# A soft mixture of experts inside a four-layer model: experts and combination joined in one block, loads and norms moved earlier, one strided maximum

**Profiler page.** How to read it: one execution, slowest core, us unless ns; L and a number is a source line. 1 busy time by engine, 2 the same in 40 slices (tenths; PEclk the granted TensorE clock), 3 DMA queues, 4 the chain that set the end, 5 groups by cost and what they waited for, 6 DMA issues and landing times. The chain is left out here.

```text
span 6139.7 us, 67726 instructions
## 1 busy us (share of the span) xinstructions
PE 5197.4 (85%) x24307; PEld 3082.3 (50%) x24466; DVE 4052.5 (66%) x7089; ACT 2541.7 (41%) x4370; POOL 1340.8 (22%) x795
## 2 busy tenths in 40 slices
PE   5888888897788887897677699999799959999798
PEld 2343333443344445676566334343688824333687
DVE  5666666654566666776899555554676666665787
ACT  3554554552455552232233255545444424455222
POOL 1434344440133332232233100000000022222000
PEclk8999999999999998898788699999899979999899
DMA  1000000000000001114321232321100042341000
GB/s 52 4 4 4 4 4 4 1 1 5 25 4 8 7 1 52 57 74 137 132 78 48 62 72 42 73 39 35 47 1 1 1 83 53 66 76 35 27 1 28
DMA packets 144385, 221.98 MB, mean 36 GB/s; under 512 B 21410, under 2 KB 78196, under 8 KB 139700
## 3 DMA queue, kind: packets, MB, share of 16 engines
q1 hardware_dynamic: 144052, 217.65, 14.0%
HBM read 146.28 MB, written 71.30 MB: 35 GB/s over the span
## 5 line engine op out<-in xcount | busy, mean ns | idle before, releaser
L416 POOL TENSOR_TENSOR l0x_SU<-l0x_SU,l0x_PT 128x1024 f32<-128x1024 f32 x192 | 463.0, 2411 | 344.0 <-ACT l0x_PT L632 343.0
L1423 DVE TENSOR_REDUCE l2x_negm<-l2x_d 128x2 bf16<-128x1024 f32 x256 | 315.0, 1231 | 251.5 <-PE l2x_d L1178 245.1
L1423 DVE TENSOR_REDUCE l3x_negm<-l3x_d 128x2 bf16<-128x1024 f32 x256 | 311.6, 1229 | 169.7 <-PE l3x_d L1175 165.8
L632 ACT ACTIVATE l0x_PT<-l0x_a 128x512 f32<-128x512 f32 x512 | 279.8, 595 | 346.4 <-PE l0x_a L522 343.6
L1291 ACT ACTIVATE l2x_PT<-l2x_a 128x512 f32<-128x512 f32 x512 | 278.0, 595 | 300.5 <-PE l2x_a L1206 251.7
L799 DVE TENSOR_REDUCE l0x_mpart<-l0x_d 128x2 f32<-128x1024 f32 x256 | 305.9, 1218 | 144.9 <-PE l0x_d L492 141.2
L1291 ACT ACTIVATE l3x_PT<-l3x_a 128x512 f32<-128x512 f32 x512 | 278.0, 595 | 229.6 <-PE l3x_a L1206 144.3
L533 PE MATMUL l0x_o<-l0x_PT,l0x_V 128*64 128x512 f32 x1024 | 297.6, 661 | 8.5 <-ACT l0x_OS L638 8.4
L521 PE MATMUL l0x_a<-l0x_QA,l0x_KHI 128*128 128x512 f32 x512 | 243.5, 476 | 63.8 <-ACT l0x_PT L632 63.8
L2589 PE MATMUL l1c_o<-l1f_XS,l1c_CT 128*128 128x256 f32 x1024 | 272.1, 419 | 6.2 <-ACT l1c_CT L2556 6.2
L1088 POOL TENSOR_TENSOR l3x_DG<-ident_b,l3x_negm 128x256 bf16<-128x256 bf16 x256 | 157.1, 619 | 531.1 <-DVE l3x_negm L1423 280.7
(11 more groups left out here) (543 smaller groups left out, 13234.3 us busy)
## 6 DMA issues: line engine op xcount, KB each, us to landing
l1f_logits<-l1a_LR SPq DMA_DIRECT2D x128, 256.0 KB, 2.4
l1c_LG<-l1f_logits SPq DMA_DIRECT2D x32, 1024.0 KB, 4.8
l1b_EW<-in_L_expert_w SPq DMA_DIRECT2D x16, 1024.0 KB, 9.1
l2x_scr<-l2x_KN SPq DMA_DIRECT2D x16, 1024.0 KB, 4.3
l3x_scr<-l3x_KN SPq DMA_DIRECT2D x16, 1024.0 KB, 4.3
l2x_KD<-l2x_scr SPq DMA_DIRECT2D x96, 128.0 KB, 6.5
l2x_QD<-l2x_scr SPq DMA_DIRECT2D x96, 128.0 KB, 9.1
l3x_KD<-l3x_scr SPq DMA_DIRECT2D x96, 128.0 KB, 5.9
```

Source lines behind the costliest of these rows:

```text
L416: nc.gpsimd.tensor_tensor(total, so_far, PT[:, i % NPAIR, :, :], ALU.add).then_inc(s_su, 1)
L632: nc.scalar.activation(PT[:, i % NPAIR, e, :], A.slot(fill)[:, :], ACT.Exp).then_inc(A.emptied, 1)
L1423: nc.vector.tensor_reduce(dst[:, 2 * h:2 * h + 2, 0], out[:, :, :], AX.X, ALU.max, negate=True)\
```

**Starting point.**

| what | value |
|---|---|
| time, median of 3 runs | 6138.71 us (6134.18 to 6145.78) |
| the profiled execution's own time | 6141.79 us |
| its span in the trace | 6139.7 us |
| PE busy | 5197.4 us (85%) |
| DVE busy | 4052.5 us (66%) |
| ACT busy | 2541.7 us (41%) |
| POOL busy | 1340.8 us (22%) |
| bytes moved by DMA | 221.98 MB, 36 GB/s on average |

**Reference program.**

```python
logits = (jnp.einsum('tzd,ed->tze', x, phi_w) + phi_b).reshape(t, z, n, p)
D = jax.nn.softmax(logits, axis=3)            # over the 32 slots of an expert
C = jax.nn.softmax(logits, axis=2)            # over the 64 experts
X_tilde = jnp.einsum('tznp,tzd->npd', D, x)
X_tilde = jnp.clip(X_tilde, -33000.0, 65000.0)
mu = jnp.mean(X_tilde, axis=-1, keepdims=True)
var = jnp.mean(jnp.square(X_tilde - mu), axis=-1, keepdims=True)
X_tilde = (X_tilde - mu) * jax.lax.rsqrt(var + LN_EPS)
X_tilde = jnp.tanh(X_tilde)
Y_tilde = jnp.einsum('npd,ndH->npH', X_tilde, expert_w) + expert_b[:, None, :]
Y = jnp.einsum('tznp,npH->tzH', C, Y_tilde)
# the layer: x = x + tanh(g_ffn[1]) * Y of layernorm(x)
```

**Modification.**

- The second and third blocks become one block. TensorE still does all four turns of experts before the first combination; VectorE computes the softmax weights of the first two combination turns inside the last two expert turns, and SP fetches the logits of the first three between the expert weights.
- The expert weights of the first turn are fetched in round 1 of the first block, into memory that holds `phi` until it has been split.
- The slot norms of expert turns 0 and 1 are done in the first block's second half, one piece every second step; those of turns 2 and 3 are done in expert turns 0 and 1.
- In the first block, the token norm of a batch is spread over 7 steps a round ahead (that of batch 1 stays where it was), and ScalarE, not VectorE, makes the rounded copy `XH` of the turned tokens. `phi` is fetched in two transfers.
- Biases are loaded in wider transfers, issued by ScalarE, into two buffers.
- In the combination, the maximum over the experts is one reduction that reads each slot's 64 logits with a stride of 32 elements, in place of six halving steps. The sum stays a `fold`.

The removed expert block is the one printed above and is cut here.

```diff
@@ -2132,8 +2132,26 @@
         def keep(name, shape, dt=F32):
             return outer.enter_context(nc.sbuf_tensor("l1f_" + name, shape, dt))
 
+        def load_experts(sp, i, t):
+            sp.dma_start(EW[:, t, :, :], ew_rows[:, (i * T + t) * EC * DC:(i * T + t + 1) * EC * DC, :]).then_inc(s_ew[t], 16)
+
+        def clipped(ch, i):
+
+
+            for t in range(T):
+                ch.step(nc.vector.tensor_scalar(XS[:, i * T + t, :], XS[:, i * T + t, :], -33000.0, 65000.0, ALU.max, ALU.min))
+            ch.settle()
+
+        def slot_norm(ch, i, dst):
+            return [lambda: clipped(ch, i)] + layer_norm_pieces(nc, ch, lambda t: XS[:, i * T + t, :], dst, st)
+
         XS = keep("XS", [P, SC, D])
+        EW = keep("EW", [P, T, EC * DC, HO])
+        XZ = keep("XZ", [P, 2, T, D])
         st = statistics(nc, g, outer, "l1f_")
+        s_ew = [g.semaphore(f"l1f_experts{t}") for t in range(T)]
+        TURNS = SC // T
+        ew_rows = dr["L1_expert_w"].rearrange("n (c p) h -> p (n c) h", p=P)
         stored = nc.dram_tensor("l1f_logits", [B * T, P, SL], F32, kind="Internal").ap()
 
         with ExitStack() as ctx:
@@ -2150,7 +2168,8 @@
             N = ROUNDS * TILES
             TURN_AT = 3
             NG = QW // NP
-            phi, phi_h, phi_l = sb("phi", [P, DC, SL]), sb("phi_h", [P, DC, SL], F32R), sb("phi_l", [P, DC, SL], F32R)
+            phi = [EW[:, c, :, :].rearrange("p a h -> p (a h)") for c in range(DC)]
+            phi_h, phi_l = sb("phi_h", [P, DC, SL], F32R), sb("phi_l", [P, DC, SL], F32R)
...
@@ -2162,9 +2181,10 @@
             lbanks = [ctx.enter_context(nc.psum_tensor(f"l1a_l{i}", [P, QW], F32)) for i in range(3)]
             tbank = ctx.enter_context(nc.psum_tensor("l1a_t", [P, S], F32))
             acc = ctx.enter_context(nc.psum_tensor("l1a_acc", [P, 4, 512], F32))
-            s_brow, s_w, s_v, s_xn = sem("bias_row"), sem("weights"), sem("chain"), sem("xn")
+            s_brow, s_v, s_xn = sem("bias_row"), sem("chain"), sem("xn")
+            s_w = [sem(f"weights{c}") for c in range(DC)]
             s_parts, s_bias, s_phi, s_lo, s_set = sem("bias_parts"), sem("bias"), sem("phi_hi"), sem("phi_lo"), sem("constants")
-            s_tf, s_te = sem("columns_filled"), sem("columns_emptied")
+            s_tf, s_th, s_te = sem("columns_filled"), sem("columns_hi"), sem("columns_emptied")
             s_lg, s_lr = sem("logits"), sem("logit_rows")
             s_st = [sem(f"stored{i}") for i in range(ROWS)]
             s_sub, s_exp, s_sum, s_dw, s_use = sem("shifted"), sem("exp"), sem("sums"), sem("weights_d"), sem("used")
@@ -2189,13 +2209,18 @@
             @block.sync
             def _(sp):
                 sp.dma_start(brow[:, :], dr["L1_phi_b"].rearrange("(r n) -> r n", r=BR)).then_inc(s_brow, 16)
-                sp.dma_start(phi[:, :, :], dr["L1_phiT"].rearrange("(c p) n -> p c n", p=P)).then_inc(s_w, 16)
+                for c in range(DC):
+                    sp.dma_start(phi[c], dr["L1_phiT"].rearrange("(c p) n -> c p n", p=P)[c]).then_inc(s_w[c], 16)
                 sp.wait_ge(s_set, 3)
                 sp.wait_ge(s_parts, 3)
                 for k, row in enumerate((0, 32, 64)):
                     sp.dma_start(biasb[row:row + 1, :].rearrange("o (r n) -> o r n", r=BR), part[:, k, :]).then_inc(s_bias, 16)
                 for n in range(N):
                     _, b, _, t, q = parts_of(n)
+                    if n == TILES:
+                        sp.wait_ge(s_lo, DC)
+                        for slot in range(T):
+                            load_experts(sp, 0, slot)
                     sp.wait_ge(s_lr, n + 1)
                     sp.dma_start(stored[b * T + t, :, q * QW:(q + 1) * QW], LR[:, n % ROWS, :]).then_inc(s_st[n % ROWS], 16)
                 for i in range(ROWS):
@@ -2219,9 +2244,8 @@
                 ch = Chain(dve, s_v)
 
                 def turned(rnd, c):
-                    dve.wait_ge(s_tf, rnd * DC + c + 1)
+                    dve.wait_ge(s_th, rnd * DC + c + 1)
                     xh, xl = XH[:, rnd % 2, c, :], XL[:, rnd % 2, c, :]
-                    ch.link(nc.vector.tensor_copy(xh, tbank[:, :]))
                     nc.vector.tensor_tensor(xl, tbank[:, :], xh.bitcast(F32), ALU.subtract).then_inc(s_te, 1)
 
                 def shift(n):
@@ -2263,29 +2287,35 @@
                     turned(0, c)
                 for c in range(DC):
                     dve.wait_ge(s_phi, c + 1)
-                    nc.vector.tensor_tensor(phi_l[:, c, :], phi[:, c, :], phi_h[:, c, :].bitcast(F32),
+                    nc.vector.tensor_tensor(phi_l[:, c, :], phi[c], phi_h[:, c, :].bitcast(F32),
                                             ALU.subtract).then_inc(s_lo, 1)
+                pieces = {}
+                for b in range(1, B):
+                    todo = pieces_of(b) + [lambda: dve.sem_inc(s_xn, 1)]
+                    for i, piece in enumerate(todo):
+                        pieces.setdefault(min(i // 2, 2) if b == 1 else (b - 2) * TILES + 3 + i, []).append(piece)
+                pieces[B * TILES + 3] = [lambda: dve.wait_ge(s_out, 4)]
+                for i in range(2):
+                    for j, piece in enumerate(slot_norm(ch, i, lambda t, i=i: XZ[:, i, t, :])):
+                        pieces.setdefault(B * TILES + 4 + 2 * (7 * i + j), []).append(piece)
                 for n in range(LEAD):
                     shift(n)
                     if n:
                         total(n - 1)
                 for n in range(N):
-                    rnd, _, k, _, _ = parts_of(n)
-                    if k == 0:
-                        pieces = pieces_of(rnd + 1) if rnd + 1 < B else []
-                        if rnd == B:
-                            half_out(0)
+                    rnd = n // TILES
+                    if n == B * TILES:
+                        half_out(0)
                     for c in turns_at(n):
                         turned(rnd + 1, c)
                     if n + LEAD < N:
                         shift(n + LEAD)
                     if n + LEAD <= N:
                         total(n + LEAD - 1)
-                    for piece in pieces[2 * k:2 * k + 2]:
+                    for piece in pieces.pop(n, []):
                         piece()
-                    if pieces and k == 2:
-                        dve.sem_inc(s_xn, 1)
                 half_out(1)
+                assert not pieces
 
             @block.scalar
             def _(act):
@@ -2296,6 +2326,10 @@
                         act.wait_ge(s_st[n % ROWS], 16 * (n // ROWS))
                     nc.scalar.copy(LR[:, n % ROWS, :], lbanks[n % 3][:, :]).then_inc(s_lr, 1)
 
+                def turned(rnd, c):
+                    act.wait_ge(s_tf, rnd * DC + c + 1)
+                    nc.scalar.copy(XH[:, rnd % 2, c, :], tbank[:, :]).then_inc(s_th, 1)
+
                 def exps(n):
                     act.wait_ge(s_sub, n + 1)
                     nc.scalar.activation(LC[:, n % RING, :], LC[:, n % RING, :], ACT.Exp).then_inc(s_exp, 1)
@@ -2306,12 +2340,16 @@
                         nc.scalar.copy(XS[:, half * 8 + 2 * i:half * 8 + 2 * i + 2, :],
                                        acc[:, i, :].rearrange("p (a d) -> p a d", a=2)).then_inc(s_out, 1)
 
-                act.wait_ge(s_w, 16)
+                turned(0, 0)
                 for c in range(DC):
-                    nc.scalar.copy(phi_h[:, c, :], phi[:, c, :]).then_inc(s_phi, 1)
+                    act.wait_ge(s_w[c], 16)
+                    nc.scalar.copy(phi_h[:, c, :], phi[c]).then_inc(s_phi, 1)
+                turned(0, 1)
                 for n in range(N):
                     if n == B * TILES + LEAD:
                         half_out(0)
+                    for c in turns_at(n - LEAD) if n >= LEAD else []:
+                        turned((n - LEAD) // TILES + 1, c)
                     rows(n)
                     if n:
                         exps(n - 1)
@@ -2375,120 +2413,47 @@
 
         with ExitStack() as ctx:
             def sb(name, shape, dt=F32):
-                return ctx.enter_context(nc.sbuf_tensor("l1b_" + name, shape, dt))
...
-                return g.semaphore("l1b_" + name)
...
-            dbanks = Banks(g, [ctx.enter_context(nc.psum_tensor(f"l1b_d{i}", [P, 512], F32)) for i in range(4)], "l1b_d", DC + T)
...
                 return ctx.enter_context(nc.sbuf_tensor("l1c_" + name, shape, dt))
 
             def sem(name):
                 return g.semaphore("l1c_" + name)
 
             N = B * T
...
+            LOADS, EARLY = 3, 2
+            XZ2, ZT, EB = sb("XZ2", [P, 2, T, D]), sb("ZT", [P, DC, S]), sb("EB", [P, 2, T, HO])
             LG, LC, CW = sb("LG", [P, LOADS, SL]), sb("LC", [P, 2, SL]), sb("CW", [P, 2, SL])
             CT = sb("CT", [P, 2, SC, P])
             tree, m, r = sb("tree", [P, SL // 2]), sb("m", [P, 2, NP]), sb("r", [P, 2, NP])
             outs = [ctx.enter_context(nc.psum_tensor(f"l1c_o{i}", [P, D], F32)) for i in range(2)]
...
```

(87 more changed lines are left out.)

**After the run.** Change in run time: -2.7%.

| what | before | after |
|---|---|---|
| time, median | 6142.24 us of 4 runs (6134.18 to 6154.59) | 5972.05 us of 4 runs (5968.83 to 5986.89) |
| ratio, with its 95% interval | | 0.9726 (0.9702 to 0.975) |
| span of the profiled execution | 6139.7 us | 5967.0 us |

The change saves 170 us, 2.7%. The prediction was 5966 us. Three lines of the page after follow: the span, each engine's busy time, and TensorE's granted clock in tenths over 40 slices.

What follows compares the result with a forecast made beforehand. VectorE and GpSimd were taken to bound each other in the combination, transfers the experts, and token norms to lengthen the first block. 93 + 35 + 45 = 173 us saved gives 5966 us, between 5920 and 6020 us.

Steps and rivals of the forecast that it cites:

- The combination: Combination turns: one reduction fits under GpSimd's product, so the subtraction starts when GpSimd ends; 3.1 us from 30 turns, 93 us.
- The reduction's price: Maximum in the combination: one reduction of 2048 elements takes about 2.5 us, four times the 0.63 us row of 512 elements.
- The row behind the step: Profile row cited for the combination: a reduction of 512 elements ran in 0.63 us with GpSimd at work.
- The prediction's way to a slower kernel: Stride of 32 makes the reduction 10 us, adding some 2.5 us a turn, and norms delay the first block: about 6190 us.
- TensorE in the combination: Combination turns: TensorE, which idles there, should follow at a better clock; no separate time was given.
- The first block: First block's half with token norms: spreading norms a round ahead returns most of a 60 us excess; counted as 45 us.
- The experts: Expert turns: transfers bound them, 12.6 MB at 249 GB/s about 51 us, 25 us less; weights and barrier about 10 more: 35 us.

**Why the prediction was right, and where a term was off.**

**What made the difference.** The kernel went from 6142.24 to 5972.05 us, and 169 us of it lie in the soft mixture of experts. Three causes carry it. The first two are shown by putting that one part back, and of the third only the early fetch is:

- The strided maximum: 88 us. With only the maximum by halving put back, the time was 6067.39 us and the combination took 414.5 us again instead of 326.5 us.
- The token norms begun five steps earlier (a round has eight) and spread out: 53 us. With only these put back, the first half of the first block took 286.3 us instead of 232.4 us, and the kernel 6036.81 us.
- The expert turns: 30 us, of which the early fetch of the first 4 MB is 12 us. Without that fetch the turns took 78.7 us instead of 66.8 us, and the kernel 5979.66 us. The other 18 us are not divided further by any run.

**The combination: right, 88 us for 93.** The prediction said that the maximum's first halving step is held by GpSimd's product, that a single reduction is not held, and that the subtraction can then start where the product ends. This is what happened: the halving step takes 5.45 us beside GpSimd and 1.23 us without it, and with the reduction the turn fell from 13.57 to 10.62 us. The 5 us too much are 30 turns in which the subtraction starts 0.10 us after the product's end, and not at it, and the product takes 4.56 in place of 4.51 us. The gain is not in VectorE's work: the six halving steps need 3.2 us when left alone (1.23, 1.74 and 0.19 us and the gaps), and the reduction that replaces them 3.74 us. It is in what may run beside GpSimd.

**The reduction's price: a miss without a cost.** It was put at 2.5 us, four times the 0.63 us of a contiguous reduction of 512 elements. It took 3.74 us. With the same count of contiguous elements it took 2.28 us, so the estimate was near for contiguous elements and the stride makes it 1.6 times as long. That cost nothing because it still ended 0.69 us before the product: with the contiguous reduction the turn was 10.58 us. The row behind the step was also weak evidence that a reduction is not held: that reduction of 0.63 us began 0.16 us before GpSimd's product. In the kernel after, the reduction begins 0.14 us behind the product and is still not held. The prediction's way to a slower kernel, a reduction of 10 us, did not come about.

**TensorE in the combination: right.** It was to follow at a better clock. The granted clock in the combination rose from 0.87 to 0.99, and with the halving alone put back it was 0.87 again. This figure is a mean between the levels of 1.2 and 2.4 GHz, and TensorE's gap in a turn shrank: before, it stood for 2.9 to 4.0 us in the dozen turns whose first eight transposes then ran slowly (1.97 in place of 1.09 us, in one turn 1.74), and after for 1.2 us. One such turn before, and one after:

```profile
3224.20 1.97 PE L2582 MATMUL l1c_t<-ident,l1c_CW 128*128 128x128 f32 x8 [3.95 <-POOL l1c_CW L2542]
```

```profile
3046.70 1.09 PE L2594 MATMUL l1c_d<-ident,l1c_CW 128*128 128x128 f32 x8 [1.17 <-POOL l1c_CW L2525]
```

**The first block: right, 50 us for 45.** The prediction took a step from 4.48 toward 3.44 us and left the first round out. The rounds with norms fell from 37 to 28.4 us, the last of them to 25.3 us, close to the 27.6 us of rounds without any. Round 0, whose norm stayed in place, took 37.4 us, and TensorE stands there for 7.43 us in front of the transposes of the second batch, until VectorE's instruction queue (DVEq) signals their norm, as this line of the timeline after shows:

```profile
2384.09 1.11 PE L2367 MATMUL l1a_t<-ident,l1a_XN 128*128 128x128 f32 x4 [7.43 <-DVEq L2294]
```

The slot norms of two expert turns did fit into the second half, which took 216.9 us against 216.3 us. Two small costs were not foreseen: the first block's start grew by 2.3 us, and the 28.4 us are not 27.6, with VectorE busy for 207 of 232 us. Of the 2.3 us, 1.2 us are VectorE's split of `phi`, which now waits behind ScalarE's second copy (it begins 13.35 in place of 12.13 us after the block's first instruction on GpSimd). The rest is not steady: with the maximum by halving put back, in the same code, this start took 25.8 us and not 27.3 us.

**The experts: right in the kind, 30 us for 35.** Transfers were to bound these turns, and they do: TensorE waits for weights in each turn behind the first, as in these two lines of the second turn, and the DMA share is 0.94.

```profile
2842.16 1.96 PE L2580 MATMUL l1c_d<-l1f_EW,l1c_ZT 128*32 128x256 f32 x16 [2.14 <-DMA l1f_EW<-in_L_expert_w]
...
2845.46 1.96 PE L2580 MATMUL l1c_d<-l1f_EW,l1c_ZT 128*32 128x256 f32 x16 [1.34 <-DMA l1f_EW<-in_L_expert_w]
```

The term that was mis-sized is the bytes, and the rate with it. The forecast of 35 us leaves 62 us of the 97 us from the last product of the first block to the first of the combination; it took 66.8 us. The prediction divided 12.6 MB of weights by 249 GB/s, which gives 51 us. After the change the stretch moved 66 us x 302 GB/s = 20 MB: the weights, the biases (2.1 MB, issued by ScalarE) and the logits of five combination turns (5.2 MB). By an estimate from these numbers they would have taken 80 us at 249 GB/s, so the higher rate made up for most of what was left out.

The sum forecast was 173 us, and 170 us were measured. The forecast was 5 us too high for the combination, 5 us too high for the experts and 5 us too low for the first block. Two of these cancel, which is luck. The three parts gave 168 us, and the end of the soft mixture 1.2 us more.

**What to carry to other kernels.**

When two engines work side by side, ask of each operation whether it can run beside the other engine, not only how long it takes alone. Here VectorE's halving step with two inputs took 5.45 us beside GpSimd's product and 1.23 us without it. One reduction with one input, which costs more work than all halving steps (3.74 against 3.2 us), saved 3 us a turn, because it ran in the product's shadow. Once the shadow bounds the turn, making the operation in it faster gives nothing (2.28 us gave 10.58 for 10.62 us). Work that another engine waits for in every round is worth beginning earlier and in small pieces, even if nothing is saved in it: this returned 53 us, with TensorE's clock at 0.99 in place of 0.88.

**What the runs showed of the hardware.**

A reduction on VectorE that reads fp32 elements 128 bytes apart took 3.74 us for 2048 elements in each partition, and 2.28 us for neighbours. GpSimd's simultaneous product of 4.55 us added only 0.1 us to the strided one (3.62 us with GpSimd idle).

In these traces the operation that began first kept the other waiting. In the first turn of the combination before, VectorE's first halving step began 0.16 us ahead of GpSimd's product: the step took 1.16 us, the product 5.35 us, and VectorE's next step, of half the size, 4.86 us. With the halving put back in the kernel after, the product began first in a later turn and took 4.51 us, and the halving step 5.45 us.

```profile
2962.38 1.16 DVE L2501 TENSOR_TENSOR l1c_tree<-l1c_LG 128x1024 f32<-128x1024 f32 x1
2962.54 5.35 POOL L2542 TENSOR_TENSOR l1c_CW<-l1c_LC,l1c_r 128x2048 f32<-128x2048 f32 x1 [95.93 <-DVE l1c_r L2521]
2963.57 4.86 DVE L2504 TENSOR_TENSOR l1c_tree<-l1c_tree 128x512 f32<-128x512 f32 x1
```
